# CIN tower with an embedding lookup: five row lookups are issued earlier, tile 4's squares are split, and the last pair's fields are shared out anew

## The diff under test

Three parts. Five lookups of tile 3 are issued ahead of the pair loop, between the sum over positions of tile 0 and the first add of pair 1, and all later ones move up by five. `SOON` goes from 5 to 4: tile 4's six squares take the split form, its rows are handled one pair earlier (in pair 3 and not in pair 4), and its layer-1 steps start at another slot and lie three slots apart and not two. In the last pair VectorE keeps five banks (20 fields); the other seven fields are two banks "L" that ScalarE scales into `fy` and GpSimd adds with four adds; VectorE adds their sum at the end, with one more operation for each half. The banks that the closing MLP writes to are now worked out from the ring.

```diff
-SOON = 5
+SOON = 4
...
+D_LAST = 5
...
 ADDS_PER_PAIR = A_BANKS + 3
-
-LOOKUPS_FIRST = 3 * LOOKUPS
+LAST_ADDS = 4
+
+
+LOOKUPS_FIRST, LOOKUPS_NEXT = 3 * LOOKUPS, 5
...
-
-TAIL_1, TAIL_2, TAIL_3 = (BK_ACC1, 2, 3, 4), (5, 0), 1
 
...
 def fields(kind, j):
 
     if kind == "D":
         return range(MB * j, min(MB * j + MB, MD))
+    if kind == "L":
+        return range(MB * (D_LAST + j), min(MB * (D_LAST + j) + MB, MD))
     return range(MD + MB * j, min(MD + MB * j + MB, M))
+
+
+def d_banks(p):
+
+    return D_LAST if p == PAIRS - 1 else D_BANKS
 
...
@@ -93,11 +102,12 @@
         d = a = 0
         for kind in ORDER:
             if kind == "D":
-                slots.append([("D", p, d)])
+                slots.append([("D", p, d)] if d < d_banks(p) else [])
                 d += 1
             else:
                 ahead, bank = divmod(EARLY + a, A_BANKS)
-                slots.append([("A", p + 1 + ahead, bank)] if p + 1 + ahead < PAIRS else [])
+                last = [("L", p, a)] if p == PAIRS - 1 and a < D_BANKS - D_LAST else []
+                slots.append([("A", p + 1 + ahead, bank)] if p + 1 + ahead < PAIRS else last)
                 a += 1
     return slots
...
-assert (len(BANKS) - 1) % RING == 0
+
+LAST_BANKS = [2 * (n % RING) + sub for n in range(len(BANKS) - 3, len(BANKS)) for sub in range(2)]
+TAIL_1, TAIL_2, TAIL_3 = (BK_ACC1, *LAST_BANKS[0:3]), LAST_BANKS[3:5], LAST_BANKS[5]
...
 def stt_count(p, j):
 
-    return p * STT_PER_PAIR + 2 * sum(len(fields("D", k)) for k in range(j + 1)) + 2 * (j == D_BANKS - 1)
+    return p * STT_PER_PAIR + 2 * sum(len(fields("D", k)) for k in range(j + 1)) + 2 * (j == d_banks(p) - 1)
...
+
+
+def last_count(j):
+
+    return PAIRS * ACT_PER_PAIR + 2 * sum(len(fields("L", k)) for k in range(j + 1))
 
...
@@ -365,6 +382,8 @@
         def drained(n):
 
             kind, p, j = BANKS[n]
+            if kind == "L":
+                return s_fy, last_count(j)
             return (s_stt, stt_count(p, j)) if kind == "D" else (s_fy, act_count(p, j))
...
+                def last_sum():
+
+                    p, h, n = PAIRS - 1, (PAIRS - 2) % 2, ADDS_PER_PAIR * PAIRS
+                    pool.wait_ge(s_fy, last_count(0))
+                    pool.wait_ge(s_fsum, n)
+                    nc.gpsimd.tensor_tensor(fy[:, h, :, 0:2, :], fy[:, h, :, 0:2, :], fy[:, h, :, 2:4, :], ALU.add).then_inc(s_fsum, 1)
+                    pool.wait_ge(s_fy, last_count(1))
+                    pool.wait_ge(s_fsum, n + 1)
+                    nc.gpsimd.tensor_tensor(fy[:, h, :, 0:2, :], fy[:, h, :, 0:2, :], fy[:, h, :, 4:6, :], ALU.add).then_inc(s_fsum, 1)
+                    pool.wait_ge(s_fsum, n + 2)
+                    nc.gpsimd.tensor_tensor(fy[:, h, :, 0, :], fy[:, h, :, 0, :], fy[:, h, :, 6, :], ALU.add).then_inc(s_fsum, 1)
+                    pool.wait_ge(s_stt, stt_count(p - 1, 0))
+                    pool.wait_ge(s_fsum, n + 3)
+                    nc.gpsimd.tensor_tensor(fsum[:, h, :, :], fy[:, h, :, 0, :], fy[:, h, :, 1, :], ALU.add).then_inc(s_fsum, 1)
...
                 last_two(0)
                 whole_sum(0)
                 position_sum(0)
+                n = LOOKUPS_FIRST + LOOKUPS_NEXT
+                for k in range(LOOKUPS_FIRST, n):
+                    look_up(k)
                 first_fields(1)
-                n = LOOKUPS_FIRST
                 for p in range(PAIRS):
...
                         first_fields(p + 2)
                     look_ahead(lookups(p))
+                last_sum()
...
+                def last_scaled_fields(j):
+
+                    p = PAIRS - 1
+                    nth = NTH["L", p, j]
+                    act.wait_ge(s_fsum, ADDS_PER_PAIR * p)
+                    act.wait_ge(s_y, nth + 1)
+                    for k, m in enumerate(fields("L", j)):
+                        for sub in range(2):
+                            nc.scalar.activation(fy[:, (p - 1) % 2, sub, m - MB * D_LAST, :],
+                                                 ps[:, 2 * (nth % RING) + sub, k * S:(k + 1) * S],
                                                  ACT.Copy, scale=emb(p, sub, m)).then_inc(s_fy, 1)
...
                         for kind, q, j in BANK_SLOTS[1 + SLOTS * p + s]:
                             if kind == "A":
                                 scaled_fields(q, j)
+                            elif kind == "L":
+                                last_scaled_fields(j)
...
                 for p in range(PAIRS):
                     n = p * STT_PER_PAIR
-                    for j in range(D_BANKS):
+                    last = d_banks(p) - 1
...
                                 nc.vector.scalar_tensor_tensor(
-                                    acc[:, sub, :] if m < MD - 1 else y, y, emb(p, sub, m),
+                                    acc[:, sub, :] if m < fields("D", last)[-1] else y, y, emb(p, sub, m),
                                     acc[:, sub, :] if m else fsum[:, p % 2, sub, :], ALU.mult, ALU.add).then_inc(s_stt, 1)
...
@@ -726,9 +778,14 @@
                         x2 = ps[:, 2 * (nth % RING) + sub, k * S:(k + 1) * S]
                         if p < LATE:
                             dve.wait_ge(s_fsum, ADDS_PER_PAIR * (p + 1))
-                            dve.wait_ge(s_stt, stt_count(p, D_BANKS - 1) - 3 + sub)
+                            dve.wait_ge(s_stt, stt_count(p, last) - 3 + sub)
                             nc.vector.scalar_tensor_tensor(x2, x2, 0.0, fsum[:, p % 2, sub, :], ALU.add, ALU.add).then_inc(s_late, 1)
                             dve.wait_ge(s_late, 2 * p + sub + 1)
+                        elif p == PAIRS - 1:
+                            dve.wait_ge(s_fsum, ADDS_PER_PAIR * PAIRS + LAST_ADDS)
+                            dve.wait_ge(s_stt, stt_count(p, last) - 3 + sub)
+                            nc.vector.scalar_tensor_tensor(x2, x2, 0.0, fsum[:, (p - 1) % 2, sub, :], ALU.add, ALU.add).then_inc(s_late, 1)
+                            dve.wait_ge(s_late, 2 * LATE + sub + 1)
                         mine = p2[:, p // 2 % 2, :]
                         dve.wait_ge(s_stt, n - 1 + sub)
...
                 def sums(t):
 
-                    pe.wait_ge(s_stt, stt_count(2 * t + 1, D_BANKS - 1))
+                    pe.wait_ge(s_stt, stt_count(2 * t + 1, d_banks(2 * t + 1) - 1))
```

More of the change, by code:

```diff
@@ L515, in scaled_fields @@
                             nc.scalar.activation(fy[:, p % 2, sub, m - MD, :], ps[:, 2 * (nth % RING) + sub, k * S:(k + 1) * S],
+                                                 ACT.Copy, scale=emb(p, sub, m)).then_inc(s_fy, 1)
+                def last_scaled_fields(j):
[7 more added lines that the diff above has]
+                                                 ps[:, 2 * (nth % RING) + sub, k * S:(k + 1) * S],
                                                  ACT.Copy, scale=emb(p, sub, m)).then_inc(s_fy, 1)
@@ L702, in _ @@
                     n = p * STT_PER_PAIR
-                    for j in range(D_BANKS):
+                    last = d_banks(p) - 1
+                    for j in range(last + 1):
                         nth = NTH["D", p, j]
```

## The computation

```python
B, M, D = 1024, 39, 16          # batch, fields, width of an embedding
e = stack([tbl_f[ids[:, f]] for f in range(39)], axis=1)         # (1024, 39, 16)

def cin_layer(x0, xk, W, b):    # S = 128 outputs
    return relu(einsum('bhd,bmd,shm->bsd', xk, x0, W) + b[None, :, None])

x1 = cin_layer(e, e, W1, b1)    # W1 (128, 39, 39)
x2 = cin_layer(e, x1, W2, b2)   # W2 (128, 128, 39)
z = concatenate([x1.sum(-1), x2.sum(-1), dense_ctx], axis=1)     # (1024, 272)
h = relu(z @ W_top1 + b_top1)   # (1024, 512)
h = relu(h @ W_top2 + b_top2)   # (1024, 256)
y = h @ W_top3                  # (1024, 1)
```

## Baseline

| | |
|---|---|
| time, median of 3 runs (lowest to highest) | 1215.29 us (1215.28 to 1216.61) |
| profiled execution | 1222.17 us, span 1220.3 us |
| TensorE matmul / VectorE / ScalarE / GpSimd busy | 96% / 88% / 56% / 74% |
| granted TensorE clock, whole span | 0.988 |
| granted TensorE clock, 80 to 100, 100 to 120, 140 to 160 us | 1.00, 0.66, 1.00 |
| granted TensorE clock, 1190 to 1205, 1205 to 1221 us | 1.00, 0.72 |
| one scaling 128x128 of ScalarE to `fy` (x1536, all forms) | 387 ns |
| two GpSimd adds 128x512 at 1191.49 us | 2.70 us |
| one GpSimd add 128x256 into `fsum` at 1194.35 us | 0.74 us |

### Profiler output for the unedited kernel

How to read it: one execution, slowest core, us unless ns; L and a number is a source line. 1 busy time by engine, 2 the same in 40 slices (tenths; PEclk the granted TensorE clock), 3 DMA queues, 4 the chain that set the end, 5 groups by cost and what they waited for, 6 DMA issues and landing times.

```text
span 1220.3 us, 18895 instructions
## 1 busy us (share of the span) xinstructions
PE 1166.2 (96%) x4946; PEld 898.1 (74%) x4946; DVE 1074.5 (88%) x3817; ACT 686.0 (56%) x2157; POOL 898.1 (74%) x926
## 2 busy tenths in 40 slices
PE   3796999999999999999999999999999999999998
PEld 2474777777777777777777677777777777777765
DVE  4374889999999999999999778999999999999966
ACT  3462546666656656666565555666556656656431
POOL 7677898888888888888888676988886455545431
PEclk9897999999999999999999999999999999999998
DMA  5101111111111111111111011111110000000000
GB/s 178 7 3 6 7 8 8 7 7 7 6 6 7 7 7 6 6 7 6 7 6 7 5 7 5 7 6 7 7 6 5 1 1 1 1 1 1 1 1 1
DMA packets 170249, 11.58 MB, mean 9 GB/s; under 512 B 163630, under 2 KB 169262, under 8 KB 170013
## 3 DMA queue, kind: packets, MB, share of 16 engines
q1 hardware_dynamic: 159901, 7.73, 7.4%
q0 software_dynamic: 10240, 2.64, 3.2%
HBM read 7.92 MB, written 0.00 MB: 6 GB/s over the span
## 4 chain that ended last, share of the span: by engine, by line
PE 62%; DVE 12%; ACT 11%; issue 6%; POOL 6%; SPq 1%; DMA 1%; another core or an unknown queue 0%; POOLq 0%; DVEq 0%; ACTq 0%
PE ps L824 17%; PE ps L825 15%; PE ps L828 15%; DVE acc L717 12%; ACT fy L515 8%; POOL looked L403 4%; PE ps L857 3%; PE ps L780 2%; PE ps L793 2%; PE ps L794 2%; PE ps L796 2%; POOL fy L412 1%; ACT ps L536 1%; PE ps L798 1%; ACT zh L535 1%
## 5 line engine op out<-in xcount | busy, mean ns | idle before, releaser
L717 DVE SCALAR_TENSOR_TENSOR acc<-ps,e,acc 128x128 f32<-128x128 f32 x3200 | 850.0, 341 | 84.1 <-PE ps L828 66.7
L824 PE MATMUL ps<-w2h,x1h 128*128 128x512 f32 (+1 forms) x1280 | 525.7, 411 | 29.6 <-ACT fy L515 13.2
L412 POOL TENSOR_TENSOR fy<-fy 128x512 f32<-128x512 f32 (+1 forms) x256 | 403.2, 1575 | 203.3 <-ACT fy L515 194.9
L825 PE MATMUL ps<-w2l,x1h 128*128 128x512 f32 (+1 forms) x1280 | 496.5, 388 | 0.0
L828 PE MATMUL ps<-w2h,x1l 128*128 128x512 f32 (+1 forms) x1280 | 495.4, 387 | 0.4 <-issue 0.4
L515 ACT ACTIVATE fy<-ps,e 128x128 f32<-128x128 f32 x1536 | 415.7, 387 | 88.2 <-PE ps L828 71.6
L403 POOL DMA_INDIRECT looked<-in_table,rows x320 | 312.4, 976 | 58.1 <-POOL fy L412 23.5
L824 PEld LDWEIGHTS ps<-w2h,x1h 128*128 128x128 f32 x1280 | 241.5, 189 | 136.2 <-DVE acc L717 35.9
L828 PEld LDWEIGHTS ps<-w2h,x1l 128*128 128x128 f32 x1280 | 241.1, 188 | 49.7 <-issue 0.9
L825 PEld LDWEIGHTS ps<-w2l,x1h 128*128 128x128 f32 x1280 | 241.5, 189 | 45.5 <-issue 6.4
L535 ACT ACTIVATE zh<-ps 128x512 fp32r<-128x512 f32 x162 | 100.0, 617 | 238.1 <-PE ps L780 207.9
(11 more groups left out here) (81 smaller groups left out, 626.2 us busy)
## 6 DMA issues: line engine op xcount, KB each, us to landing
e<-looked SPq DMA_DIRECT2D x360, 5.0 KB, 1.9
looked<-in_table,rows POOLq DMA_INDIRECT x320
e<-looked SPq DMA_DIRECT2D x120, 4.5 KB, 1.9
w_st<-in_w SPq DMA_DIRECT2D x1, 1728.0 KB
wt_sb<-in_wt SPq DMA_DIRECT2D x2, 512.0 KB
w_st<-in_w SPq DMA_DIRECT2D x1, 768.0 KB
w_sb<-in_w1a SPq DMA_DIRECT2D x1, 448.0 KB, 3.2
w1b_sb<-in_w1b SPq DMA_DIRECT2D x1, 448.0 KB, 4.1
```

What stands on the lines that cost most here:

```text
L412: nc.gpsimd.tensor_tensor(out, a, b, ALU.add).then_inc(s_fsum, 1)
L717: nc.vector.scalar_tensor_tensor(acc[:, sub, :] if m < MD - 1 else y, y, emb(p, sub, m), acc[:, sub, :] if m else fsum[:, p % 2, sub, :], ...
L824: nc.tensor.matmul(y, x1h[:, t % 2, at], w2h[:, cols], start=True, stop=False)
L825: nc.tensor.matmul(y, x1h[:, t % 2, at], w2l[:, cols], start=False, stop=False)
```

## A guess before measuring

TensorE was taken to bound the middle, tile 3's late rows the start and VectorE's last-pair operations the end. The sum 12 + 2.5 + 1 + 2 = 17.5 us gave 1197.8 us, predicted as 1198 us, range 1193 to 1203.5 us.

## On the chip

Run time stayed within half a per cent, down by 0.46%.

| | before | after |
|---|---|---|
| time, median | 1215.29 us (5 runs) | 1209.84 us (5 runs, 1209.17 to 1210.52) |
| ratio of the runs, 95% interval | | 0.9954 (0.9942 to 0.9965) |
| profiled execution, its span | 1222.17 us, 1220.3 us | 1209.32 us, 1207.3 us |
| TensorE / VectorE / ScalarE / GpSimd busy | 96% / 88% / 56% / 74% | 96% / 89% / 57% / 75% |
| layer-1 result of tile 1, 2, 3 at | 64.11, 107.22, 147.29 us | 58.13, 91.08, 136.41 us |

What follows compares the result with a forecast made beforehand.

Steps and rivals of the forecast that it cites:

- The hole at the start: Before tile 3's layer-1 work: TensorE's 11.54 us standstill goes once rows come early, about 12 us gained.
- The lookups' cost on GpSimd's list: Five earlier lookups on GpSimd: no cost was put in the sum; tile 3's last was taken as issued at 79.73 us.
- The rows: Tile 3's rows in place near 94.3 us, so ScalarE's copy moves from 107 to 94.5 us.
- sentence on the other side: GpSimd or the transfer queue delays rows as much, last adds land later: about 1219 us; slower by over 0.2%, chance 0.02.
- The slow clock: From ScalarE's copy to tile 3's layer-1 result: 2.5 us of slow clock and refilling would go.
- The split of tile 4: Tile 4's squares: six fp32 matmuls replaced by cheaper ones, about 1 us gained.
- The last pair: Kernel's end: VectorE drops 14 operations, gains two, waits 1 us for GpSimd's adds; end moves by about 2 us.
- A lookup's row and its landing: Tile 3's last lookup, issued at 79.73 us, lands by about 82.5 us, rows in place near 94.3 us.

## Review

### Why the prediction was wrong

The forecast was 1198 us (1193 to 1203.5), 17.5 us faster; it came out 5.6 us faster, 1209.84 us. The direction and the place of the gain were right, its size was not.

- **The hole at the start: 12 us forecast, and this is the step that failed.** The prediction said that, with tile 3's rows in place by 94.3 us, ScalarE "hardly waits" and the hole goes. But ScalarE's next instruction for tile 3 needs a product that GpSimd makes at the head of pair 2, behind all that stands ahead of it in GpSimd's list. In an undisturbed start of the old kernel (the last pair's fields shared out as in the change, all else as before) GpSimd reached that product at 96.6 us and waited 4.62 us for the rows. The change takes this wait away, but the list itself hardly lets the product move: from 101.22 to 97.71 us, by 3.5 us. This is the main cause of what was measured: the five lookups alone gained 3.0 us. ScalarE waited 5.92 us for the product, and TensorE's hole went from 11.3 to 7.4 us, not to nothing. The second gate could be read in the profile of before: the product's own row at 107.03 us has 4.80 us of idle time in front of it, and that, not ScalarE's 14.42, bounds how far earlier rows alone can bring the product forward.
- **The lookups' cost on GpSimd's list: put at nothing, and not nothing.** The prediction let GpSimd's list run as before, with tile 3's last lookup at 79.73 us. The five lookups took 5.95 us (56.43 to 62.38 us). In the undisturbed start GpSimd had three waits there, 1.41, 1.66 and 1.54 us, which the lookups filled; the rest pushed its list. It was done ahead of the product at 97.7 us, 1.1 us later by the times of the two traces and 1.6 us later counted from pair 0's sum, which came 0.5 us earlier in this trace.
- **The rows: forecast 12.5 us earlier, found 10.3.** ScalarE's copy, at 106.98 us in the trace of before, was forecast at 94.5 us. It came at 90.84 us, but the start of that trace is 6 us late by its stall: in the undisturbed start the copy came at 101.17 us. ScalarE was free at 86.55 us and still waited 4.29 us for the rows.
- **Behind the second gate stood a third.** With the product moved up in GpSimd's list TensorE's hole was 2.45 us, and the kernel still took 1209.80 us, since some 35 us later VectorE waited 5.38 us for GpSimd's sum of pair 4. With five lookups fewer ahead of that sum as well, the time from tile 2's to tile 3's layer-1 result fell from 45.4 to 37.9 us, and the kernel's to 1207.31 us; without the product moved up the same five lookups gained 0.8 us there. So in the changed kernel GpSimd's amount of work in the first pairs, lookups and adds together, bounds the start; it has no gap over 0.31 us but one of 1.43 us between 56 and 134 us. The prediction called GpSimd "the chain's stage after the hole" in its sentence on the other side, and gave it no price in the sum.
- **The slow clock: 2.5 us forecast, not had.** A hole of 7.4 us stayed, the granted clock was still 0.50 from 100.5 to 104 us, and matmuls of 0.39 us took 0.63. From ScalarE's copy of the product (98.06 us) to tile 3's layer-1 result it took 38.35 us, and in the undisturbed start of the old kernel (from 102.37 us) 38.29: nothing was gained behind the hole.
- **The trace that was read held a stall.** The trace of before had GpSimd idle for 7.06 us ahead of pair 1's first add; in a run with the same start it was 1.41 us. The difference comes with a stall of TensorE, VectorE and ScalarE up to 48 us in that one execution, which took 1222.17 us against a median of 1215.29. That difference of 6.9 us could be seen beforehand and was a warning. The hole itself was not made by the stall: 11.54 us with it, 11.32 without.
- **The split of tile 4: 1 us forecast, 0.8 us found** (5.6 less the 3.0 and 1.8 of the parts run alone; and 71.41 against 72.21 us between the layer-1 results of tiles 3 and 5). The size agrees, but it is less than the three gains are uncertain by, the split wasn't run alone, and that the cheaper matmuls give it isn't shown.
- **The last pair: 2 us forecast, 1.8 us alone by the times and 1.4 us by the stretch from tile 31's layer-1 result to the end.** The size is right, and so is the path: VectorE, with 14 operations less, is done with its fields at 1195.92 us and then waits 1.20 us for GpSimd's fourth add, where 1 us was foreseen.
- **A lookup's row and its landing.** A lookup's row on GpSimd is 0.96 us long, and the last one of tile 3 had landed 2.60 us after its start, 1.64 us after the end of its row. The Trainium skill, Perfetto Trace Analysis, section "DMA Instruction — SWDGE (GPSIMD)", says that the profiler's end of such an instruction is the end of making descriptors and not that of moving the data. The traces agree. The prediction counted the landing, and 11.7 us for placing the rows behind it; it left out the 0.96 us on GpSimd's list.

### What to carry to other kernels

An early transfer is worth the time to the next gate, not the length of the wait that it ends. Look for every engine that waits for the same data and whose results the others need: the shortest of their waits, here GpSimd's 4.6 us beside ScalarE's 14.2, bounds the gain as long as the lists stay as they are. Here 3.0 us were gained. When an engine has no idle time over a stretch, count its work up to each of its due dates; moving an item ahead in its list pushes the others. Here a hole that was closed in one tile opened in a later one. And when the profiled execution is longer than the median by more than the runs differ, find the stretch in which it is, before any idle time there is counted as free.

### What the runs showed of the hardware

In one execution TensorE, VectorE and ScalarE stood still together, until 47.0 to 48.4 us, with the releaser given as remote, for 3.53, 6.67 and 4.25 us, while GpSimd's lookup at 44.94 us followed the one before it after the usual 0.31 us; tile 1's layer-1 result came at 64.11 us, against 57.2 to 58.8 in the seven other traces. What stopped them wasn't found, and no run was made for it.

The clock can fall behind a short hole and not in it. With the product moved up, TensorE's first matmuls after an idle time of 2.45 us still took 0.39 us, and from 96.75 us on, while it was working, seven took 0.58 to 0.78 us before they were at 0.40 again:

```profile
96.23 0.44 PE L887 MATMUL ps<-w2h,x1l 128*128 128x512 f32 x1
...
96.75 0.78 PE L883 MATMUL ps<-w2h,x1h 128*128 128x512 f32 x1
97.32 0.63 PE L884 MATMUL ps<-w2l,x1h 128*128 128x512 f32 x1
```

With the product moved up and, as well, three lookups in pair 2 and four in pair 3 where there were seven each, the same is seen after an idle time of 2.36 us:

```profile
155.61 0.50 PE L883 MATMUL ps<-w2h,x1h 128*128 128x512 f32 x1 [2.36 <-ACT fy L554]
...
156.94 0.63 PE L887 MATMUL ps<-w2h,x1l 128*128 128x512 f32 x1
```

But not every short hole has this price. With two lookups in pair 1 and not seven, the idle time was 2.06 us, and the granted clock was 1.00 in each of the 6 us from 95 to 101 us:

```profile
95.63 0.50 PE L881 MATMUL ps<-w2h,x1h 128*128 128x512 f32 x1 [2.06 <-ACT fy L552]
...
97.57 0.39 PE L882 MATMUL ps<-w2l,x1h 128*128 128x512 f32 x1
```

What decides between the two wasn't tested. In the changed kernel's hole of 7.44 us the clock was at 0.50 before TensorE went on.
